# A decoder layer: stacked heads interleaved by four rows, one transfer for two heads, and small VectorE operations recast or moved to GpSimd

## What was changed

Feature d of a head no longer lies at row `16 * block + d` of its 64 but at row `4 * d + block`: the three blocks interleave by four, and the fourth row of each four (row 3, or 7 for the odd ones) holds maxima or selectors. The features of two heads, 32 adjacent rows of `qk`, then go with one transfer to 32 rows of `stk` that are four apart. There are 4 transfers for a block where there were 8, one transfer for all maxima where there were two, and one more for each group that writes zeros over the maxima's rows, since the score matmuls now read all 64 rows (they read 48) and `shifted` too (it read 56). A head's place among the values and outputs changes with it, so the output weights and the value bias are reordered in the preparation. On VectorE the negation of the maxima is a tensor_tensor or scalar_tensor_tensor against a constant tile instead of a tensor_scalar; the negated mean and the variance plus epsilon of the layer norms go from VectorE to GpSimd.

```diff
-STACK = 3 * HD
+STEP = HALF // HD
-STACK_DMAS = 3 * FT
-SHIFTED = STACK + FT
+STACK_DMAS = 3 * FT // 2 + 1
...
-        ORDER = (SQ, SK, SO, XO, SV, XQ, XK, XV)
+        ORDER = (SQ, SK, SV, XQ, XK, XV, SO, XO)
...
         def weights_low(dve):
+            for side in range(2):
+                last = nc.vector.tensor_copy(by_quads(identO[:, :], side), by_heads(ident[:, :], side))
+            last.then_inc(order_done, 1)
...
             for n, w in enumerate(ORDER):
+                if n == 4:
+                    for o in range(2):
+                        dve.wait_ge(w_in[6 + o], 16)
+                        for side in range(2):
+                            last = nc.vector.tensor_copy(by_quads(wout[:, o].rearrange("p m i -> p (m i)"), side),
+                                                         by_heads(wnat[:, ORDER[6 + o]].rearrange("p m i -> p (m i)"), side))
+                        last.then_inc(order_done, 1)
+                if n == 6:
+                    dve.wait_ge(bv_turned, 1)
+                    for c in range(2 * KT):
+                        last = nc.vector.tensor_copy(bvB[:, HI, c], bank[:, TURN[7], c:c + 1].broadcast_to([P, P]))
...
-            for j in range(FT):
-                rows, to = slice(HD * j, HD * j + HD), HALF * (j // 2 % 2) + HD * block
-                sp.dma_start(ch.stk[to:to + HD, ring, :, 2 * (j % 2) + j // 4], ch.qk[rows, parts]).then_inc(ch.stacked, 16)
+            for j in range(FT // 2):
+                rows = slice(2 * HD * j, 2 * HD * (j + 1))
+                sp.dma_start(ch.stk[block::STEP, ring, :, j], ch.qk[rows, parts]).then_inc(ch.stacked, 16)
+            if block == 0:
+                blank = ch.stk[2 * STEP - 1::2 * STEP, ring, 1, 0, 0:1].broadcast_to([H, FT, T])
+                for first in (STEP - 1, 2 * STEP - 1)[:2 if g < 2 else 1]:
+                    sp.dma_start(ch.stk[first::2 * STEP, ring, 0].rearrange("p j k t -> p (j k) t"), blank).then_inc(ch.stacked, 16)
...
-                    for r in range(2):
-                        sp.dma_start(a.stk[HALF * r + STACK:HALF * r + SHIFTED, s.ra, 0].rearrange("p j k t -> p (j k) t"),
-                                     a.negmT[FT * r:FT * (r + 1), :].unsqueeze(1).broadcast_to([FT, FT, T])).then_inc(a.m_in, 16)
+                    sp.dma_start(a.stk[STEP - 1::2 * STEP, s.ra, 0].rearrange("p j k t -> p (j k) t"),
+                                 a.negmT[:, :].unsqueeze(1).broadcast_to([H, FT, T])).then_inc(a.m_in, 16)
...
             def deviations():
                 if s.gl is not None:
+                    pool.wait_ge(b.moments, s.gl + 1)
+                    nc.gpsimd.tensor_tensor(b.ve[:, :], b.mv[:, :, 1], sh.eps[:, :], ALU.add).then_inc(b.var_ready, 1)
+                    nc.gpsimd.tensor_tensor(b.nmean[:, :], b.mv[:, :, 0], sh.mone[:, :].broadcast_to([P, G]), ALU.mult).then_inc(b.nmean_ready, 1)
...
-                        dve.tensor_scalar(a.negm[:, :], a.mx[:, :], sh.mfloor[:, :], -1.0 / SHIFT, ALU.max, ALU.mult).then_inc(a.negm_ready, 1)
+                        dve.scalar_tensor_tensor(a.negm[:, :], a.mx[:, :], sh.mfloor[:, :], sh.mshift[:, :].broadcast_to([P, G * H]), ALU.max, ALU.mult).then_inc(a.negm_ready, 1)
                     else:
-                        dve.tensor_scalar(a.negm[:, :], a.mx[:, :], -1.0 / SHIFT, None, ALU.mult).then_inc(a.negm_ready, 1)
+                        dve.tensor_tensor(a.negm[:, :], a.mx[:, :], sh.mshift[:, :].broadcast_to([P, G * H]), ALU.mult).then_inc(a.negm_ready, 1)
...
-                    dve.wait_ge(b.moments, s.gl + 1)
-                    wait(dve, b.nmr_ready, s.gl)
-                    dve.tensor_scalar(b.nmean[:, :], b.mv[:, :, 0], -1.0, None, ALU.mult)
-                    dve.tensor_scalar(b.ve[:, :], b.mv[:, :, 1], LN_EPS, None, ALU.add).then_inc(b.var_ready, 1)
...
-                        rows = slice(HALF * r, HALF * r + STACK)
+                        rows = slice(HALF * r, HALF * (r + 1))
...
-                        rows = slice(HALF * r, HALF * r + SHIFTED)
+                        rows = slice(HALF * r, HALF * (r + 1))
...
-                        at = (g * H + 8 * (qd // 2) + 2 * jq + qd % 2) * VC
+                        at = (g * H + 4 * qd + jq) * VC
```

More of the change, by code:

```diff
@@ L78, in __init__ @@
         self.mhalf = sb("mhalf", [P, G])
+        self.mone = sb("mone", [P, 1])
+        self.mshift = sb("mshift", [P, 1])
         self.eps = sb("eps", [P, G])
@@ L222, in setup @@
         wnat = sb("wnat", [P, 8, KT, D])
+        wout = sb("wout", [P, 2, KT, D])
+        identO = sb("identO", [P, P])
         bank = ps("setup_bank", [P, 8, 512])
@@ L234, in setup @@
         m_done, mc_done, cnt_done = sem("m_done"), sem("mc_done"), sem("cnt_done")
-        scaled, bv_split, bo_mm, bo_done = sem("scaled"), sem("bv_split"), sem("bo_mm"), sem("bo_done")
-        ORDER = (SQ, SK, SO, XO, SV, XQ, XK, XV)
+        scaled, bv_turned, order_done, bv_split, bo_mm, bo_done = sem("scaled"), sem("bv_turned"), sem("order_done"), sem("bv_split"), sem("bo_mm"), sem("bo_done")
+        ORDER = (SQ, SK, SV, XQ, XK, XV, SO, XO)
         TURN = (6, 7, 0, 1, 2, 3, 4, 5)
@@ L265, in constants @@
             nc.gpsimd.memset(sh.eps[:, :], LN_EPS).then_inc(zeroed, 1)
+            nc.gpsimd.memset(sh.mone[:, :], -1.0).then_inc(zeroed, 1)
+            nc.gpsimd.memset(sh.mshift[:, :], -1.0 / SHIFT).then_inc(zeroed, 1)
             nc.gpsimd.memset(pick[:, :, :], 0.0).then_inc(zeroed, 1)
             nc.gpsimd.memset(ones[:, :], 1.0).then_inc(zeroed, 1)
-            pool.wait_ge(zeroed, 7)
+            pool.wait_ge(zeroed, 9)
             for t in (ident, ident16):
@@ L276, in constants @@
                 nc.gpsimd.affine_select(out=sh.sel[:, :, :], in_=sh.sel[:, :, :], compare_op=ALU.not_equal, fill=SHIFT,
-                                        base=-(HALF * r + STACK), pattern=[[-1, FT // 2], [-FT // 2, KT]],
+                                        base=-(HALF * r + STEP - 1), pattern=[[-2 * STEP, FT // 2], [-STEP * FT, KT]],
                                         channel_multiplier=1).then_inc(consts, 1)
@@ L282, in turn_weights @@
             for n, w in enumerate(ORDER):
+                if n == 4:
+                    pe.wait_ge(order_done, 1)
+                    pe.wait_ge(bias_in, 16 * 8)
+                    nc.tensor.matmul(bank[:, TURN[7], 0:2 * KT], identO[:, :], bv_col[:, :], start=True, stop=True).then_inc(bv_turned, 1)
+                elif n == 6:
+                    pe.wait_ge(order_done, 3)
+                elif n == 7:
+                    pe.wait_ge(bv_split, 2)
                 pe.wait_ge(w_in[n], 16)
@@ L285, in turn_weights @@
                     for kt in range(KT):
-                        last = nc.tensor.transpose(bank[:, TURN[n], kt * D + mt * P:kt * D + (mt + 1) * P],
-                                                   wnat[:, w, mt, kt * P:(kt + 1) * P], ident[:, :])
+                        features = wout[:, n - 6, mt, kt * P:(kt + 1) * P] if n > 5 else wnat[:, w, mt, kt * P:(kt + 1) * P]
+                        last = nc.tensor.transpose(bank[:, TURN[n], kt * D + mt * P:kt * D + (mt + 1) * P], features, ident[:, :])
                 last.then_inc(w_T, 1)
-            pe.wait_ge(bv_split, 2)
-            pe.wait_ge(w_lo, 4)
+            pe.wait_ge(w_lo, 8)
             for n, wo in enumerate((SO, XO)):
@@ L316, in mask_parts, with by_heads, by_quads @@
                 nc.vector.tensor_copy(ident2[:, n], ident[:, half].unsqueeze(1).broadcast_to([P, 2, HALF])).then_inc(dup_done, 1)
+        def by_heads(t, side):
+            return t.rearrange("p (c s j d) -> p c s j d", s=2, j=4, d=HD)[:, :, side]
+        def by_quads(t, side):
+            return t.rearrange("p (c j s d) -> p c j s d", s=2, j=4, d=HD)[:, :, :, side]
         def weights_low(dve):
+            for side in range(2):
+                last = nc.vector.tensor_copy(by_quads(identO[:, :], side), by_heads(ident[:, :], side))
+            last.then_inc(order_done, 1)
             dve.wait_ge(bias_in, 16 * 8)
             nc.vector.tensor_scalar(bcol[:, :, :], bcol[:, :, :], WS, None, ALU.mult).then_inc(scaled, 1)
[L321 to L327, removed]
-            for n, w in enumerate(ORDER):
+            for n, w in enumerate(ORDER):
+                if n == 4:
+                    for o in range(2):
[8 more added lines that the diff above has]
+                        last = nc.vector.tensor_copy(bvB[:, HI, c], bank[:, TURN[7], c:c + 1].broadcast_to([P, P]))
+                    last.then_inc(bv_split, 1)
+                    dve.wait_ge(bv_split, 1)
+                    for c in range(2 * KT):
+                        last = nc.vector.tensor_tensor(bvB[:, LO, c], bank[:, TURN[7], c:c + 1].broadcast_to([P, P]), bvB[:, HI, c], ALU.subtract)
+                    last.then_inc(bv_split, 1)
                 dve.wait_ge(w_hi, n + 1)
@@ L494, in __init__ @@
         self.rstd_ready = sem(n + "_rstd_ready")
+        self.nmean_ready = sem(n + "_nmean_ready")
```

(15 more changed lines are left out.)

## The program it belongs to

```python
def _L0_attn_ref(x, Wq, bq, Wk, bk, Wv, bv, Wo, bo):       # 16 heads of 16
    def proj(W, b):
        return (x @ W.T + b).reshape(B, S, H, hd).transpose(0, 2, 1, 3)
    Q, K, V = (proj(Wq, bq), proj(Wk, bk), proj(Wv, bv))
    scores = jnp.einsum('bhqd,bhkd->bhqk', Q, K) * scale
    attn = jax.nn.softmax(scores, axis=-1)
    out = jnp.einsum('bhqk,bhkd->bhqd', attn, V)
    out = out.transpose(0, 2, 1, 3).reshape(B, S, D)
    return out @ Wo.T + bo
# _L0_xattn_ref: the same with K and V from the context, and
#   scores = jnp.where(mask == 0, 1e-09, scores) ahead of the softmax
# _L0_ffn_ref: h = gelu(x @ absmean(W_fc).T); h = layernorm(h); h @ absmean(W_proj).T

x = x + _L0_attn_ref(_layernorm(x), ...)
x = x + _L0_xattn_ref(_layernorm(x), ctx_1024, ctx_1024, mask, ...)
x = x + _L0_ffn_ref(_layernorm(x), ...)
```

## The kernel as it stood

| | us |
|---|---|
| median of 3 executions | 2541.07 |
| lowest, highest | 2536.76, 2545.76 |
| span of the profiled execution | 2536.4 |

### Its profile

The page is one execution under the profiler, slowest core; times in us unless marked ns, Lnnn a source line. Parts: engine busy times, 40 slices in busy tenths (PEclk is TensorE's granted clock), DMA queues, the critical chain, the costliest instruction groups (busy, mean ns, idle before and its releaser), DMA issues.

```text
span 2536.4 us, 70786 instructions
## 1 busy us (share of the span) xinstructions
PE 2205.3 (87%) x29031; PEld 1450.3 (57%) x29031; DVE 2036.5 (80%) x4025; ACT 1605.6 (63%) x2354; POOL 1029.3 (41%) x719
## 2 busy tenths in 40 slices
PE   3678898888889888889888888989865899999999
PEld 2435555555555555555555555555533677777776
DVE  7558888888888888888888888888753788888887
ACT  2346666666666666666666666666532777877876
POOL 2133433443344344434433443443221545555553
PEclk7789999999999999999999999999987999999999
DMA  6266676666677666666766666676431233233232
GB/s 138 44 114 110 121 128 117 121 115 121 115 124 125 117 115 119 121 116 123 121 123 115 119 120 119 119 123 117 78 62 45 75 92 99 77 96 94 79 100 59
DMA packets 441568, 268.62 MB, mean 106 GB/s; under 512 B 298320, under 2 KB 391888, under 8 KB 441296
## 3 DMA queue, kind: packets, MB, share of 16 engines
q1 hardware_dynamic: 438192, 264.37, 53.7%
q10 hardware_dynamic: 3104, 0.34, 0.1%
HBM read 54.87 MB, written 33.55 MB: 35 GB/s over the span
## 4 chain that ended last, share of the span: by engine, by line
SPq 35%; PE 35%; DVE 13%; DMA 8%; issue 6%; ACT 3%; POOL 1%; DVEq 0%; ACTq 0%; POOLq 0%
SPq L594 30%; PE ybk L1358 9%; PE hbk L1382 8%; PE product_bank L1027 5%; PE tbk L1372 4%; SPq L600 4%; DMA self_stk<-self_negmT 4%; DMA cross_stk<-cross_negmT 2%; DVE cross_mx L831 2%; DVE out_bank L863 2%; PE score_bank L949 2%; PE score_bank L969 2%; SPq L644 1%; PE exp_bank L987 1%; ACT prob L731 1%
## 5 line engine op out<-in xcount | busy, mean ns | idle before, releaser
L731 ACT ACTIVATE prob<-exp_bank 128x1024 f32<-128x1024 f32 x512 | 523.3, 1022 | 273.4 <-PE exp_bank L987 267.1
L831 DVE TENSOR_REDUCE cross_mx<-score_bank 128x8 f32<-128x1024 f32 x256 | 311.3, 1216 | 137.1 <-PE score_bank L969 136.8
L663 POOL TENSOR_TENSOR xs<-xn,xs 128x1024 f16<-128x1024 f32 x64 | 136.3, 2129 | 672.3 <-ACT xs L758 672.3
L831 DVE TENSOR_REDUCE self_mx<-score_bank 128x8 f32<-128x1024 f32 x256 | 310.5, 1213 | 98.9 <-PE score_bank L969 98.8
L663 POOL TENSOR_TENSOR ahl<-attT,ahl 128x512 f16<-128x512 f32 x128 | 148.2, 1158 | 349.9 <-ACT ahl L736 349.9
L1382 PE MATMUL hbk<-wfcT,ffn_xhl 128*128 128x512 f16 x1024 | 262.2, 379 | 6.4 <-ACT hid L1279 3.6
L1342 DVE SCALAR_TENSOR_TENSOR ghl<-tbk,lnwc,ghl 128x512 f16<-128x512 f32 x256 | 188.0, 735 | 98.1 <-ACT ghl L1273 98.0
L1358 PE MATMUL ybk<-wpT,ghl 128*128 128x256 f16 x2048 | 260.4, 273 | 0.8 <-DVE ffn_y L1327 0.7
L1358 PEld LDWEIGHTS ybk<-wpT,ghl 128*128 128x128 f16 x2048 | 197.9, 98 | 66.1 <-DVE ghl L1342 0.9
L1273 ACT ACTIVATE ghl<-tbk,lnwc 128x512 f16<-128x512 f32 x256 | 174.3, 682 | 67.5 <-PE tbk L1372 67.5
L863 DVE STREAM_TRANSPOSE out_bank<-out_bank 128x512 f32<-128x512 f32 x256 | 184.0, 719 | 37.5 <-PE out_bank L1004 37.4
(11 more groups left out here) (159 smaller groups left out, 4653.6 us busy)
## 6 DMA issues: line engine op xcount, KB each, us to landing
self_stk<-self_qk SPq DMA_DIRECT2D x768, 64.0 KB, 2.4
cross_stk<-cross_qk SPq DMA_DIRECT2D x768, 64.0 KB, 2.4
self_src<-in_x SPq DMA_DIRECT2D x32, 512.0 KB, 4.8
ctx_in<-in_ctx SPq DMA_DIRECT2D x32, 512.0 KB, 5.6
x_scratch<-xn SPq DMA_DIRECT2D x32, 512.0 KB, 4.3
ffn_src<-x_scratch SPq DMA_DIRECT2D x32, 512.0 KB, 3.8
out<-ffn_y SPq DMA_DIRECT2D x32, 512.0 KB, 3.6
self_stk<-self_negmT SPq DMA_DIRECT2D x64, 64.0 KB
```

What stands on the lines that cost most here:

```text
L663: nc.gpsimd.tensor_tensor(out, src, hi, ALU.subtract).then_inc(lo_ready, 1)
L731: act.activation(prob[:, p % 3], ebank[:, :, :], ACT.Exp, scale=EXP_SCALE).then_inc(b.exp_done, 1)
L831: dve.tensor_reduce(a.mx[:, g * H:(g + 1) * H].rearrange("p (r e j) -> p r e j", r=2, e=2)[:, :, eight], sbank[:, :, :].rearrange("p r (j ...
```

## Forecast, written ahead of the run

The prediction took SyncE's issue of transfers to bound the attention slots, with TensorE next. From 2541 us it took 115 for TensorE's idle time and added 4 for preparation, giving 2430 us, range 2370 to 2490.

## Measured

Faster: a run takes 3.9% less time than it did.

| | before | after |
|---|---|---|
| median | 2538.91 us | 2437.34 us |
| lowest, highest | 2532.17, 2545.76 | 2436.60, 2437.61 |
| span of the profiled execution | 2536.4 us | 2435.8 us (the execution took 2437.61) |

The ratio is 0.9613, with a 95% interval of 0.9594 to 0.9632: 3.9% faster.

What follows compares the result with a forecast made beforehand.

Steps and rivals of the forecast that it cites:

- The main cause: In the 64 attention slots, SyncE's issues bind the kernel: 24 stack transfers of 0.70 us each in a 27.7 us slot.
- The price is by transfer, not by byte: On SyncE, issue cost follows the number of transfers: a 512 KB load takes 0.49 us, a stack transfer 0.70.
- The way to a slower kernel that the forecast named: On SyncE, 32 scattered rows take twice as long to issue as 16: 2560 us; slower by over 0.3%, chance 0.04.
- 8.4 us less in a slot: SyncE's issue saving in each attention slot: 11 x 0.70 us for stack transfers plus 0.75 for the maxima.
- The next limit is TensorE: In attention, TensorE takes over the pace from SyncE, working 24.4 us of a 27.7 us slot and idling 3.3.
- let 1.8 of it go: Of TensorE's 3.3 us idle time in a slot, an estimated 1.8 goes: 115 us over 64 slots.
- The two waits that the forecast named: TensorE's waits in 18 cross slots: for the stack, 22.7 us, all goes; for negated maxima, 14.4 us, part goes.
- The shorter negation of the maxima: On VectorE, the 1086 ns operation becomes shorter, removing part of TensorE's 14.4 us wait in 18 cross slots.
- Preparation: a small term: Before attention, the reordering copies add an estimated 4 us.

## Afterwards

### Why the prediction was right on the cause and near in size, and where its terms missed

**The main cause.** Before, the issue of transfers by SyncE, at 0.73 us for each transfer of the stack on average, set the length of a slot of attention: outside its waits SyncE was occupied for 24.5 of the 27.96 us, and in most of the other 3.5 it waited for ScalarE's products, which it had to copy. The chain of work that ended last ran through SyncE's issues for 35% of the whole span, and for 0% after the change. The change more than halves the number of these transfers with nearly the same bytes (24 stack transfers and two of the maxima become 12, one and one of blanks). With each stack transfer split in two again and all else of the change kept, the kernel took 2549.66 us, 1.0011 of the kernel before (0.9992 to 1.0030): the gain of 3.9% hangs on the number of transfers. The forecast was 2430 us, with a gain of 111 us; the measured time is 2437.34, a gain of 101.6.

**The price is by transfer, not by byte: right.** It was read from a 512 KB load that took 0.49 us to issue beside stack transfers of 64 KB at 0.70. Transfers of 128 KB, over 32 rows that lie four apart, took 0.65 where nothing held them (2.60 us for four) and 0.73 on average, as those of 64 KB did. The way to a slower kernel that the forecast named, a doubled price for 32 scattered rows, did not come about. The forecast had SyncE spend 8.4 us less in a slot; it was 9.9 (24.5 to 14.6), of which 1.1 came from the transposes (three in two slots, where the forecast counted two in each), which took 4.2 us of a slot before and 3.1 after. The Trainium skill, page "Perfetto Trace Analysis", section "DMA Instruction — HWDGE (DVE, Sync)", says that the profiled span of such an instruction is the sequencer's and the descriptor generator's time and does not contain the movement of the data; the trace agrees, with landings 2.7 us after an issue of 0.65.

**The next limit is TensorE: right, but VectorE was nearer than thought, and the size came out near in part by luck.** The forecast put TensorE's idle time at 3.3 us of a slot and let 1.8 of it go. It was 3.19 and fell by 1.34, to 1.85. What went is, within 0.03 us, 1.17 of waits for transfers (41.7 us in 1000: stack and maxima, both chains) and 0.20 of waits for the product bank (7.0 us in 1000), which VectorE frees. TensorE's busy time fell by 0.2 us as well, which no run explains, and the slot went from 27.96 to 26.40 us. The two waits that the forecast named come to 1.03 us in a slot even if both go whole (22.7 and 14.4 us over 36 slots); the 1.8 was an estimate above them. Missing from its sum was what VectorE would do once SyncE no longer covered it. With the new layout and its fewer transfers alone the kernel took 2480.19 us, 0.9745 of before: TensorE then waited 0.67 us in a slot (24.2 us in 36 slots) for the product bank, which VectorE freed late, because it had first spent 1.09 us on the negated means, 128x4 numbers, and 0.15 on the variances. Taking these off VectorE gave the last 34 us by the ratios, 43 by the traces (64 x 0.67 is 43); the new forms of the negation went in with them, but made it no shorter. With the small operations alone, under the old number of transfers, the kernel took 2537.75 us, 0.9978 of before (0.9955 to 1.0001). So about 64 us of the gain come with the transfers alone, about 6 (0 to 11) with the small operations alone, and some 30 only where both are done. The forecast had these operations in its description and gave them no term; its 1.8 us was large enough to cover them.

**The shorter negation of the maxima: wrong.** The forecast let part of TensorE's wait for it go, as the new form would be shorter than 1086 ns. It took 1119, and the wait stayed (0.80 us each time, then 0.84). The length is not that of the operation: it ends within 0.1 us of the end of a 2.36 us GpSimd addition that reads SBUF. With that addition moved behind the other work of the slot, the negation took 284 ns and the kernel 2413.96 us, 0.9480 of before (0.9456 to 0.9504). The trace of before had the sign of it: the negated means, the same 128x4 instruction, took 0.17 us at 35.81 us, when GpSimd was idle, and 1.09 at 1041.39, when a 1.16 us GpSimd subtraction had started at 1041.30. The 1.24 us of small operations that the change saves on VectorE in a slot are for the most part this hold too.

**Preparation: a small term, over-sized.** 4 us were put in; the first exponential starts 0.8 us later (77.9 against 77.1).

In the run at 2413.96 us, moving GpSimd's addition shortened a slot by 0.40 us, from 26.40 to 26.00 (starts of the cross chain's negation from 502.6 to 1490.6 us, 38 slots). TensorE's wait for the negation fell by 0.60 us in a slot on average ((15.9 + 14.9 - 8.0) / 38), a new wait for ScalarE's values of the cross chain took 0.11 back (4.4 us in 20 cross slots), and its busy time rose by 0.10. That makes 0.39, so the shorter wait for the negation covers the gain of this step. Why the busy time rose stays open, and so does what the other GpSimd work, which moved too, would do alone.

### What to carry to other kernels

Where the chain of waits runs through the queue of the engine that issues the transfers, count transfers, not bytes: choose the layout so that one strided transfer does the work of two. Then ask which engine waits next once that limit is gone, since work taken off it can be worth little before (here some 6 us) and much after (here 34 to 43 us). An instruction on a few numbers that takes 1 us may be held, as it was here: look at what GpSimd runs beside it before changing its form.

### What the runs showed of the hardware

Small VectorE operations between SBUF tiles were held by a running GpSimd addition or subtraction until that one ended, and the hold was counted as their busy time: 128x64 numbers took 1119 ns beside a GpSimd addition and 284 without it. The hold came with all three forms: tensor_scalar (1086 ns on 128x64 numbers; on 128x4, 1.09 us held and 0.17 free), scalar_tensor_tensor (1119), tensor_tensor (585 against 225). The Trainium skill, page "SBUF — State Buffer", section "Who interferes with whom", says that a VectorE operation with two SBUF inputs contends with a GpSimd operation that reads SBUF, that tensor_scalar can contend too in a mode that uses both ports, and that whichever is issued first has the shared pair of ports for its whole length. For these operations the trace agrees, to about 0.1 us.

Two operations that overlapped GpSimd's work were not held. In the changed kernel a tensor_scalar on 128x64 numbers that reads PSUM took 0.19 us at 1039.18 us, beside a GpSimd subtraction that ran from 1039.12 to 1040.29. In the kernel before, the product of the exponentials with the counts, two SBUF inputs, took 0.27 us at 1043.00, within a GpSimd power of 128x4 numbers that the profile has from 1042.63 to 1043.65. In this second case the trace does not show a contention over the whole length of GpSimd's operation; why stays open.

Moving work between the two engines can shift a hold and not remove it. The product of the exponentials with the counts, on VectorE with both inputs in SBUF, ran 271 ns before the change and 706 ns after, when it came to lie beside GpSimd's subtraction:

```profile
L844 DVE TENSOR_TENSOR ue<-ew,cntL 128x64 f32<-128x64 f32 x18 | 4.9, 271 | 5.8 <-ACT ew L794 5.8
```

```profile
L888 DVE TENSOR_TENSOR ue<-ew,cntL 128x64 f32<-128x64 f32 x19 | 13.4, 706 | 6.2 <-ACT ew L838 6.2
```

Doubling a transfer's rows and bytes left its time to landing near the same (64 KB in 2.4 us, 128 KB in 2.7), and the DMA engines' busy share from 500 to 1500 us fell from 0.66 to 0.59 while they moved more, 131 GB/s against 119. With the transfers split in two, in the same layout, the share was 0.68 at 123 GB/s.
